# Smaller state products and column-grouped gate logits in linear attention; the experts' low cuts exchanged between VectorE and GpSimd

### Which function is being tuned?

```
x = x + 0.5 * moe(layernorm(x));  x = x + linear_attention(layernorm(x));  x = x + 0.5 * moe(layernorm(x)); ...

moe:   logits = xt @ gate_w + gate_b;  top 2 of softmax(logits);  pos = rank of the token within its expert
       he = gelu(xe @ w1[e] + b1[e]);  ye = he @ w2[e] + b2[e];  y = sum of the two rows, weighted
attn:  q' = elu(q) + 1;  k' = elu(k) + 1
       context[l] = q'[l] . cumsum(k' v)[l];  norm[l] = q'[l] . cumsum(k')[l]
       output = (context / (norm + EPS)) @ out_w + out_b
```

### What does the change do?

- Linear attention: the state keeps 17 columns per head (16 values and the sum of keys) in place of 32, so the update `pU` is 2 x 136 columns in place of 2 x 256 per chunk. The context's state products, four with the state as weights, become two with q' as weights, and they are added to the context behind its transposes, which become ordinary matmuls with the identity so that they can be summed in `pC`. On VectorE the state's update goes behind the normalisation of the context.
- Gate logits, in both routings: the gate weights become the stationary side and four tiles of tokens write to four column groups of TensorE; ScalarE copies the result and one transpose turns it back.
- Experts: VectorE cuts `w1h` alone, GpSimd the low part `w1l`; VectorE cuts both parts of `w2`.

```
@@ Router @@
     def copy_xnT(self, act, g):
         act.wait_ge(self.xT_in_psum, g + 1)
         if g >= self.BANKS:
-            act.wait_ge(self.logits_in_psum, g - self.BANKS + 1)
+            act.wait_ge(self.lT_in_psum, g - self.BANKS + 1)
...
+    def copy_logitsT(self, act, g):
+        act.wait_ge(self.lT_in_psum, g + 1)
+        if g >= 1:
+            act.wait_ge(self.logits_in_psum, g)
+        self.nc.scalar.activation(self.logitsT[:], self.pLT[g % self.BANKS], ACT.Copy).then_inc(self.lT_ready, 1)
...
-        for j in range(GT):
-            for k in range(DK):
-                last = nc.tensor.matmul(self.pL[g % self.BANKS][:, j, :],
-                                        self.xnT[g % self.BANKS][:, k, j * P:(j + 1) * P], self.gw[:, k, :],
+        for k in range(DK):
+            for j in range(GT):
+                last = nc.tensor.matmul(self.pLT[g % self.BANKS][j * self.E:(j + 1) * self.E, :], self.gw[:, k, :],
+                                        self.xnT[g % self.BANKS][:, k, j * P:(j + 1) * P],
                                         start=(k == 0), stop=(k == DK - 1))
-        last.then_inc(self.logits_in_psum, 1)
+        last.then_inc(self.lT_in_psum, 1)
+
+    def turn_logits(self, pe, g):
+        pe.wait_ge(self.lT_ready, g + 1)
+        self.nc.tensor.transpose(self.pL[g % self.BANKS].rearrange("p t e -> p (t e)"), self.logitsT[:],
+                                 self.cst["ident"][:]).then_inc(self.logits_in_psum, 1)
@@ moe_experts, VectorE @@
-            def split_w1(e, p):
+            def cut_w1(e, p):
                 dve.wait_ge(w1_loaded, landed(e))
                 dve.wait_ge(h_in_psum, after(FK * (e - 1) - 1))
-                split(w1h[p][:], w1l[p][:], w1s[:], CUTS * e, w1_split)
+                cut_high(nc.vector, w1h[p][:], w1s[:]).then_inc(high_cut, 1)
...
-            def cut_w2(e, i, p):
+            def split_w2(e, i, p):
                 dve.wait_ge(w2_loaded[p], landed(i))
                 dve.wait_ge(y_in_psum, after(NJ * (e - 1) - 1))
-                cut_high(nc.vector, w2h[p][:], w2s[p][:]).then_inc(high_cut, 1)
+                split(w2h[p][:], w2l[p][:], w2s[p][:], CUTS * e + 1, w2_split)
...
                 if not last_of_all:
-                    split_w1(e + 1, 1 - p)
+                    cut_w1(e + 1, 1 - p)
                     split_x(e + 1, 1 - p)
                 take_y(i, p, 0)
                 if not last_of_all:
-                    cut_w2(e + 1, i + p, 1 - p)
+                    split_w2(e + 1, i + p, 1 - p)
                 take_y(i, p, 1)
@@ moe_experts, GpSimd @@
-            def low_w2(e, p):
-                pool.wait_ge(high_cut, after(CUTS * e + 1))
-                cut_low(nc.gpsimd, w2l[p][:], w2s[p][:], w2h[p][:]).then_inc(w2_split, 1)
+            def low_w1(e, p):
+                pool.wait_ge(high_cut, after(CUTS * e))
+                cut_low(nc.gpsimd, w1l[p][:], w1s[:], w1h[p][:]).then_inc(w1_split, 1)
@@ linear_attention @@
+    UW = BD + 1
...
-        state, added = ph.sb("state", [P, DK, HT * VW]), ph.sb("added", [P, DK, HT * VW])
+        state, added = ph.sb("state", [P, DK, HT, UW]), ph.sb("added", [P, DK, HT, UW])
...
@@ linear_attention, TensorE, context @@
-                b, chunk, width = j % 2, slice(j * P, (j + 1) * P), HT * VW
+                b, width = j % 2, HT * UW
                 if k == 0:
-                    pe.wait_ge(state_step, after(2 * c - 1))
                     pe.wait_ge(o_step, after(c - 1))
...
-                    nc.tensor.matmul(pC[:, tokens], state[:, k, half * P:(half + 1) * P], qk[p][:, k, chunk],
-                                     start=True, stop=False)
                     for hh in range(HQ):
                         last = nc.tensor.matmul(pC[hh * VW:(hh + 1) * VW, tokens], v1[b][:, HQ * q + hh, :],
-                                                scores[b][:, HQ * q + hh, :], start=False, stop=True)
+                                                scores[b][:, HQ * q + hh, :], start=True, stop=True)
...
                         last = nc.tensor.matmul(pU[:, m * width:(m + 1) * width], kt[b][:, m * P:(m + 1) * P],
-                                                v1[b][:, m * HT:(m + 1) * HT, :].rearrange("p h e -> p (h e)"),
-                                                start=True, stop=True)
+                                                v1[b][:, m * HT:(m + 1) * HT, 0:UW], start=True, stop=True)
                     last.then_inc(u_in_psum, 1)

-            def transpose_context(c):
+            def transpose_context(c, p, j):
                 pe.wait_ge(cT_ready, after(c))
                 for q in range(H // HQ):
-                    last = nc.tensor.transpose(pC[:, q * P:(q + 1) * P], ctxT[:, q, :], ident[:])
+                    nc.tensor.matmul(pC[:, q * P:(q + 1) * P], ctxT[:, q, :], ident[:], start=(q == 0), stop=False)
+                pe.wait_ge(state_step, after(2 * c - 1))
+                heads = pC[:].rearrange("p (k h e) -> p k h e", k=DK, e=VW)
+                for k in range(DK):
+                    last = nc.tensor.matmul(heads[:, k, :, 0:UW], qk[p][:, k, j * P:(j + 1) * P], state[:, k],
+                                            start=False, stop=(k == DK - 1))
                 last.then_inc(ctx_in_psum, 1)
...
                 if when == (3, "end") and g >= 1:
                     router.logits_of(pe, g - 1)
+                    router.turn_logits(pe, g - 1)
@@ linear_attention, ScalarE, end of a step @@
+                if j == 3 and g >= 1:
+                    router.copy_logitsT(act, g - 1)
@@ linear_attention, VectorE @@
                 dve.wait_ge(state_step, after(2 * c))
+                dve.wait_ge(ctx_in_psum, after(c))
                 nc.vector.tensor_tensor(state[:], state[:], added[:], ALU.add).then_inc(state_step, 1)
...
-                if before:
-                    next_state(c - 1)
                 if second:
                     take_output(c - 2)
                 if before:
                     normed_context(c - 1)
+                    next_state(c - 1)
```

More of the change, by code:

```diff
@@ L296, with __init__ @@
 class Router:
-    def __init__(self, nc, ph, NT, E, C, x_res, norm, cst, xe, gather_row, weight, sources, pT, pL, pC):
+    def __init__(self, nc, ph, NT, E, C, x_res, norm, cst, xe, gather_row, weight, sources, pT, pL, pC, pLT):
         self.nc, self.NT, self.E, self.C, self.x_res, self.norm, self.cst = nc, NT, E, C, x_res, norm, cst
         self.xe, self.gather_row, self.weight, self.SOURCES = xe, gather_row, weight, sources
-        self.pT, self.pL, self.pC, self.BANKS = pT, pL, pC, len(pT)
+        self.pT, self.pL, self.pC, self.pLT, self.BANKS = pT, pL, pC, pLT, len(pT)
         self.gw, self.gb = ph.sb("gw", [P, DK, E]), ph.sb("gb", [P, E])
@@ L306, in __init__ @@
         self.xnT = [ph.sb(f"route_xnT{p}", [P, DK, GW]) for p in range(self.BANKS)]
+        self.logitsT = ph.sb("logitsT", [P, P])
         self.logits, self.work, self.work2, self.equal = (
@@ L320, in __init__ @@
          self.gap_ready, self.ratio_ready, self.picked_ready, self.counts_in_psum, self.place_step, self.rows_ready,
-         self.cleared) = (ph.sem("route_" + n) for n in (
+         self.cleared, self.lT_in_psum, self.lT_ready) = (ph.sem("route_" + n) for n in (
              "gate_loaded", "xn_ready", "xT_in_psum", "xnT_ready", "logits_in_psum", "pick_step", "gap_ready",
-             "ratio_ready", "picked_ready", "counts_in_psum", "place_step", "rows_ready", "cleared"))
+             "ratio_ready", "picked_ready", "counts_in_psum", "place_step", "rows_ready", "cleared", "lT_in_psum",
+             "lT_ready"))
         self.scattered = ph.pool_dma_sems("scattered", sources)
@@ L466, in moe_route @@
         pT = [ph.ps(f"pT{p}", [P, DK, GW]) for p in range(2)]
-        pL, pC = ([ph.ps(f"{n}{p}", [P, GT, E]) for p in range(2)] for n in ("pL", "pC"))
+        pL = [ph.ps(f"pL{p}", [P, 2, GT, E]) for p in range(2)]
+        pC = [ph.ps(f"pC{p}", [P, GT, E]) for p in range(2)]
+        assert GT * E == P
         norm = GroupNorm(nc, ph, "norm", NT, stats, mean, rstd, cst["neg_half"])
         router = Router(nc, ph, NT, E, C, x_res, norm, cst, xe, gather_row, weight, 4,
-                        [b[:] for b in pT], [b[:] for b in pL], [b[:] for b in pC])
+                        [b[:] for b in pT], [b[:, 0] for b in pL], [b[:] for b in pC],
+                        [b[:, 1].rearrange("p t e -> p (t e)") for b in pL])
         ZW = 2048
@@ L519, in _ @@
         def _(act):
-            in_turn([(1, lambda g: router.copy_xnT(act, g)), (2, lambda g: router.ratio_of(act, g))])
+            in_turn([(1, lambda g: router.copy_xnT(act, g)), (2, lambda g: router.ratio_of(act, g)),
+                     (1, lambda g: router.copy_logitsT(act, g))])
         @block.tensor
@@ L524, in _ @@
             in_turn([(1, lambda g: router.transposes(pe, g)), (2, lambda g: router.counts(pe, g)),
-                     (1, lambda g: router.logits_of(pe, g))])
```

(36 more changed lines are left out.)

### Where does the old version spend its time?

The page is one execution under the profiler, slowest core; times in us unless marked ns, Lnnn a source line. Parts: engine busy times, 40 slices in busy tenths (PEclk is TensorE's granted clock), DMA queues, the critical chain, the costliest instruction groups (busy, mean ns, idle before and its releaser), DMA issues. The chain is left out here.

```text
span 3491.4 us, 63399 instructions
## 1 busy us (share of the span) xinstructions
PE 2807.7 (80%) x22143; PEld 2023.7 (58%) x22143; DVE 2639.5 (76%) x4925; ACT 1692.3 (48%) x1742; POOL 1736.8 (50%) x1061
## 2 busy tenths in 40 slices
PE   4399999779889499999758977687877778766599
PEld 4399999656666399999637941232322323222498
DVE  7478778667777478778676667799998999888565
ACT  1033332223222133332232249999998999997132
POOL 4433333323332233333361049898997989995100
PEclk9999999879899699999858989999998999998799
DMA  5355555310110355555431000032130230313200
GB/s 206 129 180 171 183 178 169 124 31 29 40 37 22 103 178 171 183 177 168 132 92 36 0 31 1 13 67 61 26 73 18 63 67 19 73 39 74 65 25 25
DMA packets 241201, 303.79 MB, mean 87 GB/s; under 512 B 99012, under 2 KB 203752, under 8 KB 234984
## 3 DMA queue, kind: packets, MB, share of 16 engines
q1 hardware_dynamic: 214972, 246.06, 23.8%
q0 software_dynamic: 19456, 53.77, 4.6%
q10 hardware_dynamic: 6576, 1.37, 0.2%
HBM read 224.57 MB, written 72.37 MB: 85 GB/s over the span
## 5 line engine op out<-in xcount | busy, mean ns | idle before, releaser
L2207 ACT ACTIVATE window_pair<-window_pair,tables_offset 128x2048 f32<-128x2048 f32 x512 | 985.2, 1998 | 21.1 <-DVE window_pair L2317 16.1
L2119 PE MATMUL window_pW<-window_pair,tables_reduce 128*32 128x512 f32 x4096 | 556.8, 627 | 173.7 <-ACT window_pair L2207 140.3
L2317 DVE TENSOR_TENSOR window_pair<-window_feat,window_pB 128x1008 f32<-128x1008 f32 x512 | 607.1, 1194 | 53.6 <-PE window_pW L2119 52.7
L73 POOL TENSOR_TENSOR moe_experts_w2l<-moe_experts_w2s,moe_experts_w2h 128x2048 fp32r<-128x2048 f32 x64 | 294.5, 4602 | 581.4 <-DVE moe_experts_w2h L68 581.4
L2255 POOL TENSOR_TENSOR window_pair<-window_feat 128x1040 f32<-128x1040 f32 x256 | 512.6, 2023 | 77.6 <-PE window_pW L2119 77.4
L2255 POOL TENSOR_TENSOR window_pair<-window_feat_off,window_feat 128x1040 f32<-128x1040 f32 x256 | 515.5, 2034 | 39.1 <-PE window_pW L2119 25.9
L692 ACT ACTIVATE moe_experts_h<-moe_experts_pH,moe_experts_b1T 128x308 f32<-128x308 f32 x512 | 255.7, 518 | 422.1 <-PE moe_experts_pH L82 387.9
L68 DVE CAST moe_experts_hTh<-moe_experts_h 128x256 fp32r<-128x256 f32 x512 | 222.7, 435 | 195.3 <-ACT moe_experts_h L692 195.2
L80 PE MATMUL moe_experts_pH<-moe_experts_xTh,moe_experts_w1h 128*128 128x308 f32 x1024 | 318.9, 311 | 15.3 <-DVE moe_experts_xTl L73 15.3
L2119 PEld LDWEIGHTS window_pW<-window_pair,tables_reduce 128*32 128x32 f32 x4096 | 90.1, 110 | 388.8 <-ACT window_pair L2207 237.5
L81 PE MATMUL moe_experts_pH<-moe_experts_xTl,moe_experts_w1h 128*128 128x308 f32 x1024 | 311.8, 304 | 0.0
(11 more groups left out here) (346 smaller groups left out, 6081.4 us busy)
## 6 DMA issues: line engine op xcount, KB each, us to landing
moe_experts_w1s<-in_L_ffn_w_dram SPq DMA_DIRECT2D x64, 1024.0 KB, 5.0
moe_experts_w2s<-in_L_ffn_w_dram SPq DMA_DIRECT2D x64, 1024.0 KB, 5.4
window_wide<-window_band SPq DMA_DIRECT2D x64, 512.0 KB, 6.2
moe_experts_xr<-xe SPq DMA_DIRECT2D x64, 256.0 KB
ye<-moe_experts_yo POOLq DMA_DIRECT2D x64, 256.0 KB, 4.2
window_band<-window_prob SPq DMA_DIRECT2D x32, 512.0 KB, 4.4
xe<-moe_route_zeros SPq DMA_DIRECT2D x9, 1024.0 KB, 16.2
moe_experts_b2s<-in_L_ffn_b_dram SPq DMA_DIRECT2D x64, 128.0 KB, 3.8
```

The source lines that it names most:

```text
L73: return eng.tensor_tensor(low, whole, high.bitcast(F32), ALU.subtract)
L2119: last = nc.tensor.matmul(pW[q * FT:(q + 1) * FT, b, :], wt["reduce"][:, k].rearrange("p two h k -> p (two h k)"), pair[st % RING][:, q, : ...
L2207: nc.scalar.activation(pair[st % RING][:], pair[st % RING][:], ACT.Gelu, bias=wt["offset"][:, st:st + 1]).then_inc(s["gelu_ready"], 1)
L2317: nc.vector.tensor_tensor(pair[st % RING][:, :, 0:DVE_TOKENS].rearrange("p (b q) t -> p b q t", q=HALF), feat[p][:, :, st + 1:st + 1 + DVE ...
```

### What were the times without the change?

| | before |
|---|---|
| time, median of 3 (us) | 3487.4 (3486.35 to 3490.76) |
| profiled execution: its time / its span (us) | 3493.01 / 3491.4 |
| granted TensorE clock, mean | 0.926 |
| TensorE matmuls / weight loads busy | 2807.7 us (80%) / 2023.7 us (58%) |
| VectorE busy | 2639.5 us (76%) |
| ScalarE busy | 1692.3 us (48%) |
| GpSimd busy | 1736.8 us (50%) |

### What did the forecast say?

It took TensorE to set the experts' pace and VectorE to lead in the linear attention's steps with waits. Experts -40 us and linear attention -10 us gave 3487 - 50 = 3437 us, range 3412 to 3466.

### What happened to the run time?

New time over old: 0.9825, so faster.

| | before | after |
|---|---|---|
| time, median (us) | 3486.9 (3484.5 to 3490.8, 4 runs) | 3425.4 (3422.2 to 3434.3, 4 runs) |
| span of the profiled execution (us) | 3491.4 | 3425.0 |
| granted TensorE clock, mean | 0.926 | 0.921 |
| VectorE busy | 2639.5 us (76%) | 2762.2 us (81%) |

Ratio 0.9825, 95% interval 0.9809 to 0.984: 61 us less. By the two traces the stages share the 66 us between the profiled spans as follows; the marks are the copies of the biases, the first feature matmul, the last logits and the last remainder product.

What follows compares the result with a forecast made beforehand.

Steps and rivals of the forecast that it cites:

- TensorE sets the pace before the change: Experts: TensorE sets the pace at about 16.2 us an expert, its only steady wait being 0.74 us.
- its wait for a late output tile: Experts, ahead of the remainder product: 0.74 us behind VectorE's 2.29 us low cut; moving the cut saves 64 x 0.74 = 47 us.
- the loop after the change: Experts, from one end of the h splits to the next: 15.5 us, level with TensorE's 16.2 - 0.7.
- GpSimd's cut would be ready just when TensorE wants it: Experts: GpSimd's low cut ends about 5.9 us after the last h split, when TensorE wants it; nearly nothing given back.
- 2.3 us had been forecast: Experts: the first expert of each call starts 2.3 us later.
- the cast of the second weights would be held until GpSimd's subtraction ends: Experts, VectorE: a cast meeting GpSimd's subtraction is held until it ends (2.08 us); now the second weights' cast is held.
- the linear attention would gain about 1.5 us a group, 10 us in all: Linear attention, 8 groups of four chunks: some -1.5 us a group, -10 us in all.
- priced at 1.0 us less each: Linear attention, the two steps of a group where TensorE never waits: about -1.0 us a chunk on TensorE, an estimate.
- the state's update now stands ahead of what TensorE waits for: Linear attention, other steps: VectorE's update (0.69 us an operation, about half afterwards) precedes the feature map and scores TensorE awaits.
- the forecast's own counter-case: Longer waits lower TensorE's clock one more step per group (+36 us), GpSimd's late cut eats experts' gain: 3523 us; slower 0.06.

### Why was the prediction right, and where its reason was wrong?

**The main cause.** 43 of the 61 us come from the experts, where an expert takes 15.44 us in place of 16.2 us; with the exchange of the low cuts alone the kernel took 3444.7 us. The smaller state products alone took 10.7 us off, and some 7 us are not assigned. The cause in the experts is a loop of VectorE and GpSimd that no longer sets the period. In the kernel before it ran from the end of one expert's h cuts (VectorE's cuts of the hidden values) to the end of the next one's with nothing to spare: 1.2 + 2.3 us for both parts of the first weights, 0.8 us for the tokens, 0.4 us for an output tile, 1.2 us for the high part of the second weights, then GpSimd's 4.6 us, during which the first cast of h was held, then 5.7 us to the end of the h cuts, 16.2 us in sum. Halving GpSimd's cut alone, with VectorE's order unchanged, took 38 us off the kernel. In the changed kernel the tokens and the tile lie beside GpSimd's cut, and the loop is about as long as TensorE's own 15.44 us: neither TensorE nor, but for single waits, VectorE waits for anything within an expert.

**That TensorE sets the pace before the change, and that its wait for a late output tile is what the change removes, was wrong.** The forecast read 0.74 us ahead of the remainder product (that of an expert's last 52 tokens), 64 times, as 47 us to be had; the trace has 43.7 us in 61 waits. The number was right, the reason not. With the tile taken ahead of the first weights' low cut, and each cut on its old engine, that wait was gone and the kernel was only 5.6 us faster, at 16.1 us an expert: TensorE then waited for the h cuts. Here the steady wait on a late result was only the sign that the other side's loop was the longer one, by 16.2 - 15.44 us; moving that one result forward moved the wait. The step that failed is the identification of the limiting loop before the change. That the price came out is in part luck: the wait was as long as the loop's excess, and the exchange happened to shorten the loop by all of it. In part it is not, since the same forecast counted the loop after the change, as 15.5 us (measured 15.44 us for the period).

**That GpSimd's cut would be ready just when TensorE wants it held.** After the change TensorE waits for that cut only at the first expert of each call, 17.3 us in two waits, against 15.3 us before for VectorE's cut of the tokens: 1.0 us more a call, where 2.3 us had been forecast.

**That the cast of the second weights would be held until GpSimd's subtraction ends held.** It took 4.66 us where 1.22 us had been its time, and ended 1.09 us after GpSimd. VectorE's subtractions with an input in PSUM (0.80 and 0.41 us) ran beside GpSimd and took no longer than alone. The Trainium skill, SBUF — State Buffer, section "SBUF: two separate sides", states that VectorE's two-port operations and GpSimd share one pair of ports as an exclusive lock, kept for a whole instruction; the trace agrees, with 4.66 us against 1.22 us. The Trainium skill, Perfetto Trace Analysis, section "Optimizing Scalar/DVE Operations", warns that offloading operations between these two might not help. Here neither was relieved, as two subtractions of one size changed places (4.57 us on GpSimd, 2.29 us on VectorE), and 43 us were gained all the same: the two VectorE operations that now lie beside GpSimd's cut are not held by it.

**That the linear attention would gain about 1.5 us a group, 10 us in all, was right by the group and low in the sum.** A group of four steps went from 54.2 to 52.8 us, but its parts were not as forecast, and that they met is luck. The two steps in which TensorE never waits had been priced at 1.0 us less each and lost about 1.5 us each (11.7 to 10.2 us, and 13.0 to 11.5 us in the third group); the two with waits grew by 1.5 us together. Between the first and the last context copy the stage lost 13.6 us, with its start and its end 17.3 us, by the traces; the kernel with the smaller state products alone was 10.7 us faster. The start (3 us) and the last groups (5 us over eight steps) had been left out of the sum.

**That the state's update now stands ahead of what TensorE waits for was right, and the forecast's own counter-case came in part.** That case was longer waits that lower TensorE's clock in one more step of each group, at 4.5 us each. The wait for the feature map rose from 0.53 to 1.96 us. In the second of the five full groups the scores behind it took 2.07 us in place of 1.13 us, and the granted clock of the stretch was 0.64, most of it at 1.2 GHz, where the same step had 1.00, or 2.4 GHz, before. The windows after (from, to, length, busy us of PE, PEld, DVE, ACT, POOL with their instructions, granted clock, DMA share, GB/s): that step in the second group, in the third and in the sixth, and one without a wait:

```profile
833.00:842.00 9.00, 9.00 (x68) 6.90 (x67) 4.15 (x15) 1.62 (x2) 1.57 (x2) 0.64 0.03 10
...
887.00:894.00 7.00, 7.00 (x42) 5.55 (x39) 3.81 (x13) 1.37 (x2) 1.93 (x3) 0.51 0.00 0
...
1042.00:1050.00 8.00, 7.60 (x81) 6.13 (x81) 4.14 (x11) 3.12 (x5) 2.67 (x3) 1.00 0.05 18
...
862.90:873.00 10.10, 10.08 (x89) 7.85 (x89) 8.15 (x24) 3.89 (x7) 5.07 (x7) 1.00 0.17 56
```

and the step before the change:

```profile
863.00:872.00 9.00, 8.48 (x71) 7.04 (x72) 6.46 (x20) 3.22 (x5) 2.84 (x4) 1.00 0.11 31
```

The clock fell behind this wait in all five full groups, and not in the sixth, where the wait was as long (1.96 us). Where it fell at once, the step counted from one context copy to the next takes 14.2 us; where it fell a little later, as in the third group, that step takes 12.8 us and part of the slow stretch lies in the next. The two steps with waits take 31.2 us together on average, before 29.6 us: 1.5 us a group, where the counter-case had 4.5 us. The gain in the other two steps, 3 us, outweighed it. With the update put off behind the next step's feature map, the wait fell to 1.2 us, a group to 49.8 us, and the kernel to 3410.5 us.

### What carries over to other kernels?

Before pricing a steady wait, follow the waiting side's loop once round, through every engine in it, and compare its length with the waiter's own work. The wait comes off only as far as the loop gets shorter, and the gain ends at the waiter's own work. An operation that another engine's instruction holds counts into that loop until the holder ends, so see what lies beside the holder. Where the order on an engine changes, ask what stands behind the operation that moved back: 0.8 us of state update put there cost 3 us a group, through a longer wait and a lower clock.

### What was not expected of the hardware?

TensorE's clock fell to 1.2 GHz behind five of six waits of 1.96 to 1.97 us, each of which followed a full step at 2.4 GHz. In the kernel with the later update it fell behind two waits of 1.14 to 1.15 us (the scores there took 2.08 us) and stayed at 1.00 behind three of 1.14 to 1.20 us; a wait of 0.53 us in the same place before the change left it at 1.00. What decides between the waits of the same length, no run here shows.
